# Fusion convolutions of a vision tower: the last 64 channels packed over all 128 partitions, columns reordered

**Trace summary.** How to read it: one execution, slowest core, us unless ns; L and a number is a source line. 1 busy time by engine, 2 the same in 40 slices (tenths; PEclk the granted TensorE clock), 3 DMA queues, 4 the chain that set the end, 5 groups by cost and what they waited for, 6 DMA issues and landing times.

```text
span 188.5 us, 3187 instructions
## 1 busy us (share of the span) xinstructions
PE 168.6 (89%) x1072; PEld 147.0 (78%) x1072; DVE 94.4 (50%) x277; ACT 61.8 (33%) x147; POOL 102.4 (54%) x219
## 2 busy tenths in 40 slices
PE   7999998899996799337999899999999999999970
PEld 5877775468764487237989799999999999999960
DVE  1006989899878882685962022442222222201045
ACT  0354637675544473850021042222222222221000
POOL 1399975851004204106884788887888787322212
PEclk9999999999999999855799999999999999999998
DMA  5997049999999910001222920000000122010333
GB/s 181 328 392 302 0 132 284 261 280 280 271 271 283 356 42 5 0 2 56 84 84 60 308 67 3 0 0 5 0 0 22 66 78 71 21 41 26 84 131 97
DMA packets 13635, 23.44 MB, mean 124 GB/s; under 512 B 1788, under 2 KB 10001, under 8 KB 13491
## 3 DMA queue, kind: packets, MB, share of 16 engines
q1 hardware_dynamic: 10862, 18.68, 33.0%
q0 software_dynamic: 1248, 2.76, 4.1%
q10 hardware_dynamic: 1508, 1.80, 2.9%
HBM read 17.92 MB, written 5.31 MB: 123 GB/s over the span
## 4 chain that ended last, share of the span: by engine, by line
PE 69%; DVE 11%; POOL 7%; DMA 6%; issue 4%; ACT 2%; DVEq 0%; ACTq 0%; POOLq 0%
PE ps L1177 20%; PE ps L1190 15%; PE ps L1051 7%; DVE conv L746 6%; PE ps L986 6%; POOL slot_rows L483 5%; PE ps L1112 2%; PE ps L974 2%; PE ps L965 2%; DMA diag_s<-slot_results 2%; PE ps L994 2%; PE ps L1113 2%; DMA slot_rows<-sent,slots 1%; PE ps L995 1%; PE ps L968 1%
## 5 line engine op out<-in xcount | busy, mean ns | idle before, releaser
L1177 PE MATMUL ps<-conv 128*128 128x128 f32 x384 | 45.9, 276 | 1.4 <-ACT conv L663 1.4
L1177 PEld LDWEIGHTS ps<-conv 128*128 128x128 f32 x384 | 45.0, 193 | 2.1 <-ACT conv L663 2.1
L746 DVE SCALAR_TENSOR_TENSOR conv<-conv,vecs 128x240 f32<-128x240 f32 (+1 forms) x94 | 36.7, 450 | 7.9 <-ACT conv L553 7.4
L1190 PE MATMUL ps<-w_s,conv 128*128 x192 | 33.5, 326 | 0.0
L932 DVE COPY arena<-ps 128x192 f32<-128x192 f32 x16 | 5.7, 358 | 51.2 <-PE ps L1190 51.2
L1190 PEld LDWEIGHTS ps<-w_s,conv 128*128 128x128 f32 x192 | 30.9, 190 | 0.0
L663 ACT COPY conv<-ps 128x256 f32<-128x256 f32 x16 | 6.0, 372 | 64.4 <-PE ps L1168 50.8
L491 POOL DMA_INDIRECT slot_results<-arena,home x16 | 17.6, 1102 | 14.5 <-DVE arena L932 11.3
L986 PE MATMUL ps<-arena 128*128 128x288 f32 x72 | 17.6, 406 | 0.0
L483 POOL DMA_INDIRECT slot_rows<-sent,slots x10 | 11.9, 1192 | 10.4 <-DVE slots L856 7.6
L881 DVE COPY conv<-w_s 128x1536 f32 x16 | 15.6, 972 | 2.0 <-issue 2.0
(11 more groups left out here) (230 smaller groups left out, 254.8 us busy)
## 6 DMA issues: line engine op xcount, KB each, us to landing
w_s<-in_w SPq DMA_DIRECT2D x8, 576.0 KB, 15.3
w_s<-in_w SPq DMA_DIRECT2D x8, 384.0 KB
slot_rows<-zero SPq DMA_DIRECT2D x1, 2048.0 KB, 22.8
arena<-in_x SPq DMA_DIRECT2D x4, 432.0 KB, 9.6
w_s<-in_w SPq DMA_DIRECT2D x8, 192.0 KB
pw_s<-in_pw SPq DMA_DIRECT2D x1, 1152.0 KB, 11.4
...
```

Source lines behind the costliest of these rows:

```text
L746: ins = nc.vector.scalar_tensor_tensor(out=o, in0=a, scalar=w, in1=o, op0=ALU.mult, op1=ALU.add)
L1177: last = mm(p1_ps[i % 2][:, c * P:(c + 1) * P], w1_cur[:, i % 2, k * F + c * P:k * F + (c + 1) * P], xs[:, i % 2, k * P:(k + 1) * P], star ...
L1190: last = mm(y_ps[i % 2], hT[:, i % 2, k * P:(k + 1) * P], w2_flat[:, bass.ds(expert * (FK * D) + k * D, D)], start=(k == 0), stop=(k == FK ...
```

**Starting point.**

- median of three runs: 189.78 us (189.42 to 190.37)
- the profiled execution, its own time: 190.27 us
- its span, first to last instruction: 188.5 us
- TensorE granted clock, mean over the span: 0.961
- busy: PE, DVE, POOL, ACT: 168.6, 94.4, 102.4, 61.8 us
- last instruction of the fusion on DVE (line 758) ends: 70.9 us
- first indirect DMA of the router: 85.5 us
- SP issues `pw_s`: 5.85 to 7.02 us

**Task.**

```python
loc = dwconv(gelu(conv(x, pl_w, pl_b, stride=16)), pl_dw, pl_pw, pl_pwb)
g = gelu(conv(wavelet_packet(x), pg_w1, pg_b1))
glob = conv(gelu(dwconv(g, pg_dw, pg_pw, pg_pwb)), pg_w2, pg_b2)
h = (1.0 - gate) * loc + gate * glob
h = relu(dwconv(h, f1_dw, f1_pw, f1_pwb))      # dwconv: 3x3 depthwise, then 192x192 pointwise
h = relu(dwconv(h, f2_dw, f2_pw, f2_pwb))
h = dwconv(loc + h, f3_dw, f3_pw, f3_pwb)
...
h = layernorm(h + attn(h))
h = layernorm(h + top-2-of-8 experts(h) + spectral term(h))
```

**Change tried.** The columns of a half g are laid out by patch row, group of four images (h = 0, 1), patch and image, so that a patch row is two runs of 24 columns. In the fusion, tile t=1 is packed: four images of a half stand in the LO partitions and the other four in the HI partitions, so that it is 128 partitions x 144 columns (`QPX`) in place of 64 x 288. The depthwise weights of t=1 and its diagonal matrices stand in both partition halves.

For the pointwise product PE now makes the first 128 outputs for the two image groups apart (144 columns each, in banks b and b+1): a product over 128 channels, and then two over 64 partitions each, LO for h = 0 and HI for h = 1. The last 64 outputs are two products with 64 output columns and one with a block-diagonal matrix `pwd_s`, loaded by a new DMA. ACT evacuates both banks at once, and t=1 in one instruction. The local branch's t=1 is written in two pieces into a packed copy, `locp`. For f = 2 the packed result is spread out again for `token_rows`: DVE copies the LO quarter and ACT the HI quarter (`upper_quarter`) into `low`, whose partition 64 is the row of ones. The unit's t=1 is added first there. The router's `vt` is twice as wide, its products number eight in place of four, and `gm` is made in eight pieces in place of four. Host code permutes `x`, the output and the weights accordingly.

```diff
+        layout_s = sb("layout_s", [P, P // QB + 4 * DB])
+        blk_s = layout_s[:, 0:P // QB]
+        img_s = layout_s[:, P // QB:].rearrange("p (q m) -> p q m", q=4)
+        pwd_s = sb("pwd_s", [P, 2, P])
...
+        locp = act_a[:, 2, 0:2 * QPX]
+        low = loc[:, 2]
...
             sp.dma_start(pw_s[:], pw).then_inc(d_pw, 16)
+            sp.dma_start(pwd_s[:], pwd).then_inc(d_pw, 16)
             sp.dma_start(layout_s[:], layout).then_inc(d_misc, 16)
...
+                for q in range(4):
+                    half = gm[r, q // 2 * HPX:(q // 2 + 1) * HPX]
                     nc.gpsimd.tensor_tensor(
-                        gm[r, g * HPX:(g + 1) * HPX].rearrange("p (n b) -> p n b", b=HB),
-                        ft[:, f, 1:SEQ].unsqueeze(2).to_broadcast([B, SEQ - 1, HB]),
-                        mask[:, g * HB:(g + 1) * HB].unsqueeze(1).to_broadcast([B, SEQ - 1, HB]),
+                        quarter_of(half, q % 2).rearrange("p y (x b) -> p y x b", b=QB),
+                        ft[:, f, 1:SEQ].rearrange("p (y x) -> p y x", y=G).unsqueeze(3).to_broadcast([B, G, G, QB]),
+                        mask[:, q * QB:(q + 1) * QB].unsqueeze(1).unsqueeze(1).to_broadcast([B, G, G, QB]),
                         ALU.mult).then_inc(bk_rdy, 1)
...
-                for t, rows_ in ((0, A), (1, LO)):
-                    pool.wait_ge(pw_ev, 20 + 3 * g + (1, 3)[t])
-                    nc.gpsimd.tensor_tensor(glob[rows_, t, c], act_a[rows_, t, c], loc[rows_, t, c],
-                                            ALU.add).then_inc(summed, 1)
+                qc = quarters(g)
+                pool.wait_ge(pw_ev, 18 + 2 * g + 1)
+                nc.gpsimd.tensor_tensor(glob[:, 0, c], act_a[:, 0, c], loc[:, 0, c], ALU.add).then_inc(summed, 1)
+                pool.wait_ge(pw_ev, 18 + 2 * g + 2)
+                nc.gpsimd.tensor_tensor(glob[:, 1, qc], act_a[:, 1, qc], locp[:, qc], ALU.add).then_inc(summed, 1)
...
-                        act.wait_ge(d_pw, 16)
+                        act.wait_ge(d_pw, 32)
...
+            def to_quarters(n, bank, g):
                 act.wait_ge(pw_mm, n)
-                nc.scalar.activation(dst[LO, 1, c:c + HPX // 2], ps[r, bank, 0:HPX // 2], func, bias=bias,
+                for h, r in enumerate((LO, HI)):
+                    nc.scalar.activation(locp[r, quarters(g)].rearrange("p (y x) -> p y x", y=G),
+                                         quarter_of(ps[LO, bank, 0:HPX], h), ACT.Identity,
+                                         bias=vcol("bias2", 1, LO)).then_inc(pw_ev, 1)
+
+            def both_quarters(n, bank, dst, g, func, bias, scale=1.0):
+                act.wait_ge(pw_mm, n)
+                nc.scalar.activation(dst[:, 1, quarters(g)], ps[:, bank, 0:QPX], func, bias=bias,
                                      scale=scale).then_inc(pw_ev, 1)
...
-                evacuate(n + 2, b + 1, loc[LO, 1, px(g)], LO, ACT.Identity, vcol("bias2", 1, LO))
+                to_quarters(n + 2, b + 1, g)
...
-                for h, r in enumerate((LO, HI)):
-                    half_rows(n + 5, b + 3, glob, g, h, r, ACT.Identity, gate[r, 7:8], gate[r, 3:4])
+                both_quarters(n + 5, b + 3, glob, g, ACT.Identity, gate[:, 7:8], gate[:, 3:4])
...
-                evacuate(n + 1, b, act_a[:, 0, px(g)], A, fn, vcol("fb", 2 * f))
-                for h, r in enumerate((LO, HI)):
-                    half_rows(n + 2, b + 1, act_a, g, h, r, fn, vcol("fb", 2 * f + 1, r))
+                act.wait_ge(pw_mm, n + 1)
+                nc.scalar.activation(act_a[:, 0, px(g)].rearrange("p (y h x) -> p h y x", y=G, h=2),
+                                     ps[:, b:b + 2, 0:QPX].rearrange("p h (y x) -> p h y x", y=G), fn,
+                                     bias=vcol("fb", 2 * f)).then_inc(pw_ev, 1)
+                both_quarters(n + 2, b + 3, act_a, g, fn, vcol("fb", 2 * f + 1))
...
+            def upper_quarter(g):
+                act.wait_ge(dw_done, 6 + 4 * 2 + 2 * g + 1)
+                nc.scalar.copy(quarter_of(low[LO, px(g)], 1),
+                               act_b[HI, 1, quarters(g)].rearrange("p (y x) -> p y x", y=G)).then_inc(up_copied, 1)
+
+            upper_quarter(0)
...
+            upper_quarter(1)
...
-                def rect(buf, g, t, rows_, dy, dx, sy, sx):
+                def rect(buf, g, t, dy, dx, sy, sx):
                     y0, y1, x0, x1 = max(0, -dy), G - max(0, dy), max(0, -dx), G - max(0, dx)
-                    v = buf[rows_, t, g * HPX:(g + 1) * HPX].rearrange("p (y x) -> p y x", y=G)
-                    return v[:, y0 + sy:y1 + sy, (x0 + sx) * HB:(x1 + sx) * HB]
+                    if packed and t:
+                        v = buf[:, t, quarters(g)].rearrange("p (y x) -> p y x", y=G)
+                        return v[:, y0 + sy:y1 + sy, (x0 + sx) * QB:(x1 + sx) * QB]
+                    v = buf[:, t, g * HPX:(g + 1) * HPX].rearrange("p (y x) -> p y x", y=2 * G)
+                    return v[:, 2 * (y0 + sy):2 * (y1 + sy), (x0 + sx) * QB:(x1 + sx) * QB]
...
+                    for k, (g, t) in reversed(order) if low_g is not None else order:
 
                         dve.wait_ge(tap_mm, help_at + k + 1)
                         dve.wait_ge(v_done, mark[k])
-                        c = slice(g * HPX + G * HB, (g + 1) * HPX)
-                        nc.vector.tensor_tensor(dst[rows_, t, c], ps[rows_, 4 * g + 2 + t, G * HB:HPX],
-                                                dst[rows_, t, c], ALU.add).then_inc(dw_done, 1)
-
-            two = [(0, A), (1, LO)]
+                        if t:
+                            c = slice(g * QPX + G * QB, (g + 1) * QPX)
+                            o, a = dst[:, 1, c], ps[:, 4 * g + 3, G * QB:QPX]
+                        else:
+                            o = dst[:, 0, g * HPX + 2 * G * QB:(g + 1) * HPX]
+                            a = ps[:, 4 * g + 2, 2 * G * QB:HPX]
+                        nc.vector.tensor_tensor(o, a, o, ALU.add).then_inc(dw_done, 1)
+                        if t and low_g is not None:
+                            dve.wait_ge(dw_done, 6 + 4 * 2 + 2 * g + 1)
+                            nc.vector.tensor_copy(
+                                quarter_of(low[LO, g * HPX:(g + 1) * HPX], 0),
+                                act_b[LO, 1, quarters(g)].rearrange("p (y x) -> p y x", y=G)).then_inc(low_copied, 1)
...
-                for t, rows_ in two:
...
+                qc = quarters(g)
+                nc.vector.scalar_tensor_tensor(out=act_a[:, 0, c], in0=loc[:, 0, c], scalar=gate[:, 0:1], in1=glob[:, 0, c],
+                                               op0=ALU.mult, op1=ALU.add).then_inc(mixed, 1)
+                nc.vector.scalar_tensor_tensor(out=act_a[:, 1, qc], in0=locp[:, qc], scalar=gate[:, 1:2], in1=glob[:, 1, qc],
+                                               op0=ALU.mult, op1=ALU.add).then_inc(mixed, 1)
...
-            nc.vector.tensor_tensor(vt[:], lgv[:, :, E:E + 1].to_broadcast([P, NT, P // HB]),
-                                    blk_s.unsqueeze(1).to_broadcast([P, NT, P // HB]), ALU.mult).then_inc(vt_rdy, 1)
+            nc.vector.tensor_tensor(vt[:], lgv[:, :, E:E + 1].to_broadcast([P, NT, P // QB]),
+                                    blk_s.unsqueeze(1).to_broadcast([P, NT, P // QB]), ALU.mult).then_inc(vt_rdy, 1)
...
-                        c = g * HPX + h * HPX // 2
-                        last = mm(ps[r, bank, 0:HPX // 2], pw_s[:, conv_, k, MB], src[:, t, c:c + HPX // 2],
+                        rows_ = HI if t == 1 else A
+                        last = mm(by_row(ps[r, bank, 0:QPX]), pw_s[rows_, conv_, k, MB],
+                                  quarter_of(src[rows_, t, g * HPX:(g + 1) * HPX], h),
                                   start=(k == 0), stop=(k == 1), skip_group_check=True)
                 last.then_inc(pw_mm, 1)
...
-                pointwise(2, loc, g, b + 2, 2, MA, A)
+                mm(ps[:, b + 2, 0:HPX], pw_s[:, 2, 0, MA], loc[:, 2, c], start=True, stop=False)
+                mm(ps[:, b + 2, 0:HPX], pw_s[HI, 2, 1, MA], loc[HI, 1, c], start=False, stop=True).then_inc(pw_mm, 1)
                 if g == 0:
                     pe.wait_ge(attn_rdy, 1)
                 low_outputs(2, loc, g, b + 3, 2)
...
-                b = 4 * g
-                src = act_b
+                b, qc = 4 * g, quarters(g)
                 pe.wait_ge(dw_done, 6 + 4 * f + 2 * g + 2)
-                pointwise(3 + f, src, g, b, 0, MA, A)
-                low_outputs(3 + f, src, g, b + 1, 0)
+                c = slice(g * HPX, (g + 1) * HPX)
+                for h in range(2):
+                    mm(by_row(ps[:, b + h, 0:QPX]), pw_s[:, 3 + f, 0, MA], quarter_of(act_b[:, 0, c], h),
+                       start=True, stop=False)
+                for h, r in enumerate((LO, HI)):
+                    last = mm(ps[:, b + h, 0:QPX], pw_s[r, 3 + f, 1, MA], act_b[r, 1, qc], start=False, stop=True)
+                last.then_inc(pw_mm, 1)
```

(70 more changed lines are left out.)

68 lines of the change are left out of this document (34 added, 34 removed).

**Outcome.** The edit saved 1.2% of the run time.

The changed kernel takes 186.78 us (median of 5 runs, 186.18 to 188.84) against 189.78 (189.42 to 190.37) before: ratio 0.9877, interval 0.9845 to 0.9909. The forecast was 186.9. Medians and ranges are those of all runs, while executions more than 1.5% above the fastest of their kernel are left out of all ratios here. The profiled execution is the slowest of the five (188.84 us, span 187.0), and most of the reason can be read in it.

The account below looks back on a forecast made before the run. PE bounds the fusion's first half, latencies count in the second, PE and DVE tie at its end. 2.07 - 0.28 + 0.73 + 0.29 + 0.25 - 0.15 - 0.08 = 2.83 us off 190.27, median 0.49 lower: 186.9 us, range 185.4 to 188.5.

Parts of the forecast that it names:

- First half: PE in the fusion, 45.66 to 58.12 us: products, taps and way to ACT, 12.46 us to 10.39, gain 2.07.
- Unit (1,1): PE's taps and way to ACT in this fusion unit: 3.74 us to 3.01, gain 0.73.
- Second sum: End of the fusion: POOL's packed second sum takes 0.50 us in place of 0.79, gain 0.29.
- DVE's end: DVE's last taps, adds and copy, 66.38 to 70.94 us: 4.56 us becomes 4.31, gain 0.25.
- branches(1): Just ahead of the fusion: two shape changes add 0.4 us, PE's earlier start saves 0.12, loss 0.28.
- Late squares: ACT's squares wait behind the upper-quarter copy, mostly covered by PE's group 1: 0.15 us lost, bounds 0 and 0.45.
- `vt`: Behind the fusion: this router tile has 80 elements more, 0.08 us lost.
- shape changes eat it: Rival: 64-partition pair runs one after the other, changes into or out of new shapes cost 0.3 us: 188.4; chance 0.14.
- Short runs cost: Rival: shorter row runs cost 5 ns a row in DVE's branch operations and PE's t=0 taps: 188.0 us; chance 0.07.
- hidden anyway: Rival: the gain stays hidden because the router's data are late: 189.8 us; chance 0.02.
- ACT is late: Rival: the squares' delay comes through whole, the HI copy with it, 0.7 us less gain: 187.6; chance 0.08.
- The clock falls: Rival: PE's clock drops to 1.2 GHz, near 192 us if lasting from unit (1, 1) to the tokens; chance 0.05.

Follow-up runs that it names:

- e1: The changed kernel, unaltered, run once more: 187.45 us, ratio 0.9866.
- e5: Changed kernel with the branches' second products over all 128 rows again, the rows without weights zeroed at the start: 186.94 us, ratio 0.9851.
- e2: Changed kernel with ACT's upper-quarter copy of the second half moved behind the first two squares of the token rows: 187.72 us, ratio 0.9865.
- e3: Changed kernel with zero-padded weights, so that every pass of a fusion product is 128 by 128: 187.45 us, ratio 0.9859.
- e6: Changed kernel with the loads of `pwd_s` and `layout_s` put behind SP's wait for `w1_zero`: 187.94 us, ratio 0.9858.
- e11: As e7, but the branches' second products keep their passes over 64 rows: 185.31 us, ratio 0.9737.
- e9: Changed kernel with the nine-column gate products issued twice ahead of fusion product (0,0): 191.54 us over 12 runs, ratio 1.0043.
- e10: As e7, but the gate products stay ahead of fusion product (0,0): 186.18 us, ratio 0.9810.
- e7: Changed kernel with e2, e4, e5 and e6 joined: 184.94 us, ratio 0.9741.
- e12: e7 once more, beside two variants of it on one chip: 184.79 us, ratio 0.9710.
- e4: Changed kernel with the gate products moved from ahead of fusion product (0,0) to behind products (1,0) and (1,1): 186.68 us, ratio 0.9820.

**Why the prediction was right, and where it was not.**

The time is right (186.78 for 186.9; e1's runs have 187.45, also in the range), but not every step is, and the errors cancel. By the steps, with e1's trace, whose 186.87 us lie near the first median:

- *First half:* 2 products 1.86 + 1.82, three taps 3.48 + 1.80, way to ACT 1.17: 10.13 us for 10.39 forecast, gain 2.33 for 2.07. A product is 0.1 cheaper than its working because the pair runs side by side (0.24 us, where the middle, 0.37, was taken).
- *Unit (1,1):* 61.42 - 58.45 = 2.97 (3.01), gain 0.77 for 0.73. The stretch before it stayed (2.19 for 2.22).
- *Second sum:* from ACT's 61.42 to 63.23 it takes 1.81 us, 2.30 before: gain 0.49 for 0.29. The sum itself is as taken (0.49 for 0.50). What was not counted is that ACT's two evacuations in front of it became one: before, they ran as this row of ACT's timeline in the kernel before, ending at 65.51, and the sum began at 65.59.

```profile
64.73 0.78 ACT L563 ACTIVATE conv<-ps,vecs 64x144 f32<-64x144 f32 x2
```

- *DVE's end:* 67.58 - 63.23 = 4.35 (4.31), gain 0.21 for 0.25. This agrees by luck. The terms as they are written give 4.56 - 0.59 - 0.13 - 0.71 + 0.28 + 0.30 + 0.40 = 4.11 us, not 4.31. What made up for the slip is a wait that was not counted: DVE starts 0.26 us behind POOL's sum, because it waits for ACT's middle tap, where it started 0.09 behind it before. Its ten tap operations take 3.13 us for 3.85, as forecast.
- *branches(1):* the shapes cost 0.35 us (0.34 by e5), where two changes at 0.2 were taken. Of the 0.12 us credited for the earlier start 0.06 came: the second products start 1.80 us behind the products of line 1062, 1.86 before. Net loss 0.29 for 0.28.
- *Late squares:* the step that failed. Forecast at 0.15 with bounds 0 and 0.45, it cost 0.54 (7.56 - 7.02 us), more than the upper bound. The cover was thought to be PE's 4.6 us of group 1. It was not enough: in the kernel before, the chain that ended last runs through PE's token products up to the last `zc`; in e1 it runs from DVE's first add at 66.72 through ACT's copy and squares, POOL's roots and DVE's `zc`. e2, in which the copy alone moves, has the 7.03 of before.
- *`vt`:* from that `lgv` product to the slots (line 901) 6.47 us before, 6.56 in e1: 0.09 for 0.08. The eight patch products stayed hidden (1.14 us left in the first profile, 0.45 in e1).

Together 2.33 + 0.03 + 0.77 + 0.49 + 0.21 - 0.29 - 0.54 - 0.09 = 2.91 us for 2.83 forecast; the 0.03 is the stretch. e1's slots come 84.49 - 81.75 = 2.74 us earlier; the rest is that its products of line 1062 start 0.18 us later than before, 0.14 of which the first profile, without a wait for images, does not have.

By its own time e1 is 190.27 - 186.87 = 3.40 us shorter than the profiled execution before, so 0.66 us came behind the slots, where the forecast had the same lengths. 0.56 of it lies between the first and the last indirect DMA: 88.87 us before, 88.31 in e1. Over all profiles, whose work there is the same but for `gm`, this stretch takes 88.18 to 89.00, so a difference of this size can come from one execution to the next and need not be the change's. The forecast allowed for it in another way, by the 0.49 us between the profiled execution before and the median.

Of the rivals, *shape changes eat it* is out: the pair runs side by side, and a change costs 0.15 to 0.2 (e1, e3, e5). *Short runs cost* is out too (6 ns at most, where 30 were feared), and so is *hidden anyway*. *ACT is late* happened in its mechanism, at 0.54 of its 0.7 us, and was hidden in the total by what the fusion gained more. *The clock falls* happened too, in some executions, and not where it was looked for: in product (0,0) and the taps behind it, with PE busy all the time and not in a gap. It cost 1.67 us where a profile caught it (the changed kernel, e6), which is most of what the slowest run, 188.84, has over e1's 186.87, and the interval is wide for it. The Trainium skill's TensorE: Matmul & The Clock Gate (Why this matters for your kernels) warns of idle gaps; here the clock fell without one, and in e3 and e11 right behind gaps of 0.80 and 0.60 us.

The cause of the fall is not shown. For the nine-column products speaks that doubling them made the low stretch last to 54 us in place of 51 and put all 12 runs above what the added work explains (e9), and that two of six runs are late with them in front (e10) and none of ten with them moved (e7, e12). Against it stands that two of six beside none of ten can be chance, that only two of the seven profiles with the products once in front (the changed kernel, e1, e2, e3, e5, e6, e10) have a fall there, and that e4 kept two groups with the products moved. Also open is why the kernel before, with the same products in the same place, shows no such groups. Its product (0,0) behind them has passes of 288 columns; padded passes of 144 in e3 left five of six runs within 0.7 us, but that was not tried apart.
